# Graph attention layer: the neighbour mask as a 33rd column of the score sums

## The edit

The products get a 33rd column per slot and head. ScalarE writes into it the mask times -1e30 for the 7 neighbour slots of each tile (0 for the long item), and GpSimd writes 0 into the own slot's column once. VectorE's sums run over 33 elements, and its masking operation stays for the long item alone. Before it sums an item VectorE waits for that item's column; before ScalarE writes a column it waits until the sums of the item before are done. The diff, without the views of the product buffer in the second, unused path:

```diff
-        prod = sb("prod", [P, SLOTS, D])
+        prod_rows = sb("prod_rows", [P, SLOTS * H * (DK + 1)])
+        prod = prod_rows[:].rearrange("p (s h e) -> p s h e", h=H, e=DK + 1)
...
             g.memset(gath[:, GATH_RING - 1, NBRS - 1], 0.0).then_inc(gath_zeroed, 1)
+            g.memset(prod[:, SELF, :, DK], 0.0).then_inc(gath_zeroed, 1)
...
-            pool.wait_ge(gath_zeroed, 2)
+            pool.wait_ge(gath_zeroed, 3)
...
+            def mask_column(p):
+                t = tile_of(p)
+                if p >= 1:
+                    act.wait_ge(scores_ready, p + (1 if p > LONG else 0))
+                if t is not None:
+                    act.wait_ge(masks_ready, 1 if t < EARLY else 2 if t < EARLY + 3 else 3)
+                rows = mask[:, t if t is not None else 0]
+                af(prod[:, 0:NBRS, :, DK], rows.unsqueeze(2).to_broadcast([P, NBRS, H]), ACT.Copy,
+                   scale=MASKED if t is not None else 0.0).then_inc(mask_col, 1)
...
             act.wait_ge(h1_shift_ready, 1)
             act.wait_ge(x_mean_ready, 1)
+            act.wait_ge(gath_zeroed, 3)
             for j in range(ITEMS + 2):
                 if 0 <= j - 2 < ITEMS:
                     h1_copy(j - 2)
+                if j < ITEMS:
+                    mask_column(j)
                 if j >= 3:
                     spread_2(j - 3)
...
+            def multiply(first, end, rows_of_keys, rows):
+                return v.tensor_tensor(prod[:, first:end, :, 0:DK], rows_of_keys[:, first:end, 0:D].rearrange("p s (h d) -> p s h d", d=DK),
+                                       rows.rearrange("p (h d) -> p h d", d=DK).unsqueeze(1).to_broadcast([P, end - first, H, DK]), ALU.mult)
+
+            def add_up(first, end, at):
+                return v.tensor_reduce(sc[:, at + first:at + end].rearrange("p s h -> p (s h)"),
+                                       prod[:, first:end].rearrange("p s h e -> p (s h) e"), AX.X, ALU.add)
...
-                        v.tensor_tensor(prod[:, 0:FIRST], gath[:, 0, 0:FIRST, 0:D], rows.unsqueeze(1).to_broadcast([P, FIRST, D]),
-                                        ALU.mult).then_inc(first_products, 1)
+                        multiply(0, FIRST, gath[:, 0], rows).then_inc(first_products, 1)
                         dve.wait_ge(first_products, 1)
-                        v.tensor_reduce(sc[:, 0:FIRST].rearrange("p s h -> p (s h)"),
-                                        prod[:, 0:FIRST].rearrange("p s (h d) -> p (s h) d", d=DK), AX.X, ALU.add)
+                        dve.wait_ge(mask_col, 1)
+                        add_up(0, FIRST, 0)
...
-                v.tensor_reduce(sc[:, a * SLOTS:(a + 1) * SLOTS].rearrange("p s h -> p (s h)"),
-                                prod[:].rearrange("p s (h d) -> p (s h) d", d=DK), AX.X, ALU.add).then_inc(scores_ready, 1)
...
+                dve.wait_ge(mask_col, p + 1)
+                add_up(0, SLOTS, a * SLOTS).then_inc(scores_ready, 1)
...
             def maximum(p):
-                dve.wait_ge(masked_scores, p + 1)
+                if p == LONG:
+                    dve.wait_ge(masked_scores, 1)
+                else:
+                    dve.wait_ge(scores_ready, product_no(p, 0) + 1)
...
                 if now:
-                    mask_scores(j)
+                    if j == LONG:
+                        mask_long_scores()
                     maximum(j)
                     shift(j)
```

More of the change, by code:

```diff
@@ L104, in build @@
         gath = sb("gath", [P, GATH_RING, SLOTS, 2 * D])
-        prod = sb("prod", [P, SLOTS, D])
+        prod_rows = sb("prod_rows", [P, SLOTS * H * (DK + 1)])
+        prod = prod_rows[:].rearrange("p (s h e) -> p s h e", h=H, e=DK + 1)
+        plain_prod = prod_rows[:, 0:SLOTS * D].rearrange("p (s d) -> p s d", d=D)
         pv = sb("pv", [P, 2, SLOTS, D])
@@ L184, in build @@
         d_p = adj_ring[:, 3, 0:N].bitcast(F32)
[L185 to L188, removed]
+        d_k = plain_prod[:, 0:2, :].rearrange("p a (b d) -> p (a b) d", d=DK)
+        d_q = plain_prod[:, 2, 0:DK]
+        d_qt = plain_prod[0:DK, 3, 0:P]
+        d_t = plain_prod[:, 4:6, :].rearrange("p a b -> p (a b)")
         d_ctx = pv[:, 0, 0]
@@ L232, in build @@
         scores_ready = sem("scores_ready")
+        mask_col = sem("mask_col")
         masked_scores = sem("masked_scores")
@@ L1073, in products @@
                         dve.wait_ge(first_gathered, 16 * FIRST)
-                        v.tensor_tensor(prod[:, 0:FIRST], gath[:, 0, 0:FIRST, 0:D], rows.unsqueeze(1).to_broadcast([P, FIRST, D]),
-                                        ALU.mult).then_inc(first_products, 1)
+                        multiply(0, FIRST, gath[:, 0], rows).then_inc(first_products, 1)
                         dve.wait_ge(first_products, 1)
-                        v.tensor_reduce(sc[:, 0:FIRST].rearrange("p s h -> p (s h)"),
-                                        prod[:, 0:FIRST].rearrange("p s (h d) -> p (s h) d", d=DK), AX.X, ALU.add)
+                        dve.wait_ge(mask_col, 1)
+                        add_up(0, FIRST, 0)
                     dve.wait_ge(gathered[r], 16 * (NBRS * (t // GATH_RING + 1) - late))
                     if t == 0:
-                        v.tensor_tensor(prod[:, FIRST:], gath[:, 0, FIRST:, 0:D], rows.unsqueeze(1).to_broadcast([P, SLOTS - FIRST, D]),
-                                        ALU.mult).then_inc(prods_ready, 1)
+                        multiply(FIRST, SLOTS, gath[:, 0], rows).then_inc(prods_ready, 1)
                         return
@@ L1089, in products @@
                     rows = long_q[:]
-                v.tensor_tensor(prod[:], keys(p, a)[:, :, 0:D], rows.unsqueeze(1).to_broadcast([P, SLOTS, D]), ALU.mult).then_inc(prods_ready, 1)
+                multiply(0, SLOTS, keys(p, a), rows).then_inc(prods_ready, 1)
             def product_no(p, a):
@@ L1097, in scores, with mask_long_scores @@
                 if p == 0:
-                    v.tensor_reduce(sc[:, FIRST:SLOTS].rearrange("p s h -> p (s h)"),
-                                    prod[:, FIRST:].rearrange("p s (h d) -> p (s h) d", d=DK), AX.X, ALU.add).then_inc(scores_ready, 1)
+                    add_up(FIRST, SLOTS, 0).then_inc(scores_ready, 1)
                     return
-                v.tensor_reduce(sc[:, a * SLOTS:(a + 1) * SLOTS].rearrange("p s h -> p (s h)"),
-                                prod[:].rearrange("p s (h d) -> p (s h) d", d=DK), AX.X, ALU.add).then_inc(scores_ready, 1)
[L1104 to L1113, removed]
+                dve.wait_ge(mask_col, p + 1)
+                add_up(0, SLOTS, a * SLOTS).then_inc(scores_ready, 1)
+            def mask_long_scores():
+                n = WIDE - 1
+                dve.wait_ge(scores_ready, product_no(LONG, 1) + 1)
+                dve.wait_ge(masks_ready, 4)
+                v.scalar_tensor_tensor(out=sc[:, 0:n], in0=long_mask[:].unsqueeze(2).to_broadcast([P, n, H]), scalar=MASKED,
                                        in1=sc[:, 0:n], op0=ALU.mult, op1=ALU.add).then_inc(masked_scores, 1)
             def maximum(p):
-                dve.wait_ge(masked_scores, p + 1)
+                if p == LONG:
+                    dve.wait_ge(masked_scores, 1)
+                else:
+                    dve.wait_ge(scores_ready, product_no(p, 0) + 1)
                 v.tensor_reduce(mx[:], sc[:, 0:width(p)].rearrange("p s h -> p h s"), AX.X, ALU.max).then_inc(max_ready, 1)
```

## The program it belongs to

```python
mask = adj.astype(jnp.float32) + jnp.eye(n, dtype=jnp.float32)
q = (h @ Wq.T + bq).reshape(n, N_HEADS, D_K)
k = (h @ Wk.T + bk).reshape(n, N_HEADS, D_K)
v = (h @ Wv.T + bv).reshape(n, N_HEADS, D_K)
scores = jnp.einsum('nhd,mhd->hnm', q, k) / jnp.sqrt(jnp.float32(D_K))
scores = jnp.where(mask[None, :, :] == 0, jnp.float32(-1000000000.0), scores)
attn = jax.nn.softmax(scores, axis=-1)
ctx = jnp.einsum('hnm,mhd->nhd', attn, v).reshape(n, D_MODEL)
attn_out = ctx @ Wo.T + bo
h1 = _layer_norm(h + attn_out, ln1_g, ln1_b)
ff = jax.nn.relu(h1 @ W1.T + b1) @ W2.T + b2
```

## Where the time went without the edit

| | |
|---|---|
| median of 3 runs | 297.14 us (295.37 to 302.87) |
| the profiled execution's own time | 296.67 us |
| its span | 294.8 us |
| TensorE busy | 251.3 us (85%) |
| VectorE busy | 229.6 us (78%) |
| ScalarE busy | 160.4 us (54%) |
| GpSimd busy | 168.3 us (57%) |
| mean granted TensorE clock | 0.935 of full speed |

### One profiled run, no edit

The page is one execution under the profiler, slowest core; times in us unless marked ns, Lnnn a source line. Parts: engine busy times, 40 slices in busy tenths (PEclk is TensorE's granted clock), DMA queues, the critical chain, the costliest instruction groups (busy, mean ns, idle before and its releaser), DMA issues.

```text
span 294.8 us, 4759 instructions
## 1 busy us (share of the span) xinstructions
PE 251.3 (85%) x1548; PEld 215.6 (73%) x1548; DVE 229.6 (78%) x343; ACT 160.4 (54%) x474; POOL 168.3 (57%) x155
## 2 busy tenths in 40 slices
PE   1999999957587989889798999899599993899880
PEld 1444478947486979779788999799499992799770
DVE  0796914839899999999999999999989679972111
ACT  1053446632648968777675566556265762365650
POOL 6310037778565767768676778878787778100011
PEclk9999999756669999999999999999889999899997
DMA  7999979999777844335354544474463324100000
GB/s 225 349 400 405 385 258 359 392 377 376 252 246 215 265 125 122 106 100 154 92 144 130 141 126 124 125 239 103 127 184 96 89 55 121 29 1 22 18 18 17
DMA packets 31096, 52.44 MB, mean 178 GB/s; under 512 B 6905, under 2 KB 12669, under 8 KB 30955
## 3 DMA queue, kind: packets, MB, share of 16 engines
q1 hardware_dynamic: 17816, 27.41, 27.5%
q0 software_dynamic: 10528, 19.98, 23.8%
q10 hardware_dynamic: 2726, 4.73, 4.2%
HBM read 60.70 MB, written 6.42 MB: 228 GB/s over the span
## 4 chain that ended last, share of the span: by engine, by line
PE 34%; DVE 22%; issue 19%; POOL 17%; ACT 4%; DMA 3%; POOLq 1%; DVEq 0%; ACTq 0%
PE psum L555 10%; POOL gath L452 10%; POOL adj_ring L452 7%; PE psum L570 5%; DVE sc L1101 5%; DVE prod L1090 5%; PE psum L602 4%; DVE idx L1022 4%; PE psum L620 4%; PE psum L543 4%; PE psum L633 4%; DVE pv L1147 3%; DMA xt<-in_x_t_dram 2%; ACT squares L801 2%; PE psum L579 1%
## 5 line engine op out<-in xcount | busy, mean ns | idle before, releaser
L452 POOL DMA_INDIRECT gath<-kv_table,idx x112 | 133.7, 1193 | 72.5 <-issue 57.4
L633 PE MATMUL psum<-w,hid 128*128 128x256 f32 x272 | 64.6, 390 | 9.8 <-ACT hid L838 9.8
L620 PE MATMUL psum<-h_t,w 128*128 128x128 f32 x544 | 67.3, 276 | 0.9 <-ACT h_t L906 0.9
L620 PEld LDWEIGHTS psum<-h_t,w 128*128 128x128 f32 x544 | 65.1, 192 | 2.1 <-ACT h_t L906 1.1
L633 PEld LDWEIGHTS psum<-w,hid 128*128 128x128 f32 x272 | 51.4, 195 | 17.7 <-ACT hid L838 11.3
L602 PE MATMUL psum<-eye,pv 128*128 128x128 f32 x288 | 38.6, 293 | 15.1 <-DVE pv L1147 15.1
L602 PEld LDWEIGHTS psum<-eye,pv 128*128 128x128 f32 x288 | 35.2, 152 | 17.4 <-issue 11.6
L801 ACT ACTIVATE squares<-adj_ring,minus_half 128x2048 f16<-128x2048 int32 x16 | 32.0, 1998 | 22.7 <-DVE gath L1015 17.9
L838 ACT ACTIVATE hid<-psum,b_fold 128x128 f32<-128x128 f32 x136 | 38.6, 371 | 1.6 <-PE psum L620 1.4
L1101 DVE TENSOR_REDUCE sc<-prod 128x64 f32<-128x2048 f32 x17 | 38.9, 2285 | 0.6
L1147 DVE TENSOR_TENSOR pv<-gath,psum 128x2048 f32<-128x2048 f32 x16 | 36.6, 2287 | 1.5
(11 more groups left out here) (140 smaller groups left out, 289.1 us busy)
## 6 DMA issues: line engine op xcount, KB each, us to landing
adj_ring<-in_adj_dram SPq DMA_DIRECT2D x64, 256.0 KB, 9.8
kv_table<-gath ACTq DMA_DIRECT2D x16, 256.0 KB, 5.7
gath<-kv_table SPq DMA_DIRECT2D x13, 256.0 KB, 3.4
w<-in_w_dram SPq DMA_DIRECT2D x2, 1024.0 KB, 7.0
out_dram<-outs SPq DMA_DIRECT2D x15, 128.0 KB, 3.2
gath<-kv_table,idx POOLq DMA_INDIRECT x112, 3.6
xt<-in_x_t_dram SPq DMA_DIRECT2D x3, 512.0 KB, 9.4
wkvq<-in_w_kvq_dram SPq DMA_DIRECT2D x1, 512.0 KB, 4.8
```

The lines of the kernel that those rows point to most:

```text
L452: pool.indirect_dma_start(dst, None, table, bass.IndirectOffsetOnAxis(ap=ids, axis=0), bounds_check=N - 1, oob_is_err=False).then_inc(done ...
L620: last = mm(bank[FF1_BANK + f // HALF_FB][:, bass.ts(f % HALF_FB, P)], w1[:, k, bass.ts(f, P)], h1_t[:, k], start=f % HALF_FB == 0 and k = ...
L633: last = mm(dst, hid[:, f], w2[:, f], start=False, stop=f == FB - 1, skip_group_check=True)
```

## Measured

Run time went up by 1.8%.

| | before | with the change |
|---|---|---|
| median | 296.97 us (4 runs) | 302.41 us (4 runs) |
| ratio of the times | 1 | 1.0178, 95% interval 1.0106 to 1.0251 |
| the profiled execution's own time | 296.67 us | 302.3 us |
| its span | 294.8 us | 300.6 us |
| VectorE, ScalarE busy | 229.6, 160.4 us | 227.7, 162.6 us |

The change made the kernel slower by 5.4 us of the medians.

The account below looks back on a forecast made before the run. The prediction took ScalarE to set the pace at the start, VectorE's weighing until 156.36 us, then GpSimd's gathers up to the long rows. Its terms, +4.5 - 1.2 = +3.3 us, gave 300.3 us, range 297.5 to 303.3.

Parts of the forecast that it names:

- The cost at the start: At the first item VectorE's first score sum must wait for ScalarE's mask column; exponent sums begin near 69.5 us, +4.5 us.
- The saving: On VectorE in each item: masking (0.22 us) and about 0.03 us of handover go, each sum +0.07 us; net 0.18 us.
- The saving counts while VectorE's weighings pace the gathers: In the gather ring: GpSimd's gathers wait for VectorE's weighing until 156.36 us, six or seven items, -1.2 us.
- Behind that the saving is slack: After 156.36 us GpSimd issues gathers without a pause up to the long rows; VectorE's saving there is slack.
- The chance of 0.84 for a change within 2%: Whole kernel's time: within 2% 0.84, faster by over 2% 0.02, slower by over 2% 0.14.

## Review

### Why the prediction came out as it did

The main cause of the loss is one wait at the start. The change writes the first item's mask column at the head of ScalarE's item loop, behind TensorE's row sums of x and ScalarE's copy of the means, and VectorE's first score sum waits 9.55 us for it. With the column written 8.7 us earlier (54.06 instead of 62.75) and the rest of the change kept, the kernel took 296.31 us instead of 302.41; with only that wait added to the kernel before, and no column at all, it took 303.07 us instead of 296.92.

- **The cost at the start, forecast +4.5 us from VectorE's work that now stands behind the wait: right in mechanism and size.** First weighing 70.37 instead of 65.72 us, +4.65. A look at the wait alone would mislead: the sum starts 10.02 us later, but only 4.65 arrive, mostly since 4.48 us of idle time on VectorE lay in front of the exponent sums; another 0.51 us was a wait for the gather before the second product, and the masking is gone.
- **The saving, forecast 0.18 us per item: measured 0.19.** Turns with a scan went from 11.93 to 11.74 us. The 33rd element cost 2353 - 2285 = 68 ns, forecast 0.07. The Trainium skill, "VectorE: DVE Perf Modes", section on the TRN2 errata, gives (N + 151) cycles at 0.96 GHz for an fp32 tensor_tensor of N elements. As an estimate that is 2291 ns for the products' 2048 elements, measured 2285; carried over to the sum, which is a tensor_reduce over 2112 elements, it is 2357 ns, and the trace agrees with 2353.
- **The saving counts while VectorE's weighings pace the gathers, forecast -1.2 us up to 156 us: right.** The weighing that starts at 153.22 before starts at 156.72, +3.50, so 4.65 - 3.50 = 1.15 us had come back.
- **Behind that the saving is slack: nearly.** At the long item's weighing the delay was +2.93 us, 0.6 less. In between it is GpSimd's gathers that the chain follows. Most of them take 1.00 us to issue, some 2 to 3 us, and most of the 0.6 us came back at two of the long ones (2.83 to 2.64 us, 2.84 to 2.64). The last row block of the long item was issued 1.7 us later than before (241.66 against 239.98) and took 4.46 us instead of 3.26 to land, but its own issue took 2.22 us instead of 1.00; the block before it had taken 2.23 and now 1.00. From the end of the issue to landing it is 2.24 against 2.26 us, so the landing was no slower. Why the long issues got shorter was not tried.
- **The step that is missing is TensorE's clock behind the long item.** The forecast's sum ended with +3.3 us and took all that follows to move with the first weighing. In the profile it came to +2.93 us at the long item's weighing and then 2.80 us more, because its 32 slot sums, the transposes that add its weighed values, ran mostly at a granted clock of 0.50, in 6.49 instead of 3.69 us. In one execution with TensorE's gap before them filled by unused transposes the clock stayed at 1.00 and they took 3.68 us; the times of that kernel (median 300.5 us, mean of ten 301.07) do not show clearly that it is faster than the changed one (302.41, mean of four 301.87). That the lower clock cost 2.80 us in the profiled execution is shown; that the gap brought it about is likely and not shown.

So the forecast of 300.3 us was 2.1 us low: direction, main cause and range held. The term for the clock was absent, and that the range reached far enough up to hold it was not worked out from anything. The chance of 0.84 for a change within 2% fits the ratio of 1.0178, but its interval reaches over 2%.

What stays open is how far the late start makes the clock fall late. Of the four kernels with TensorE's gap open, the two profiled with the late start had slow slot sums (6.49 and 5.67 us) and the two without had fast ones (3.69 each); but of the changed kernel's four runs three had 302.3 to 303.1 us at a mean clock of 0.911 to 0.914, and one 299.6 us at 0.922, which suggests that the same program can end either way. The kernel before varies as much, from 295.03 to 302.97 us over 19 runs, at mean clocks from 0.942 to 0.905. No trace shows in which stretch those other runs lost their time.

### What to carry to other kernels

When an operation is moved from a busy engine to an idle one, the place in the idle engine's program counts more than its duration: ask, for the first item as for the steady state, what that engine waits for ahead of it, and write down what stands behind the new wait. Here a saving of 0.19 us a turn could not pay for one wait of 9.55 us in front of the loop, of which 4.65 us reached the first weighing; with the column written ahead of that wait no loss was measured (296.31 against 296.92 us). And where a delay moves a stretch in which TensorE has idle time just before a run of dependent matmuls, add the price of that run at the lower clock to the upper end of the range.

### What the runs showed of the hardware

The granted clock made the same instructions of the same size differ by a factor of 1.75: 32 transposes of 128 x 128 took 3.69 us at 1.00 and 6.49 us mostly at 0.50, and 32 one-column products 3.90 us and, wholly at 0.50, 6.82 us. In the kernel before, TensorE paused for 4.67 us up to 249.85, the clock fell to 0.50 near 250 us and was at 1.00 again from 254 us on, before the slot sums began at 255.39; in the changed kernel a shorter pause of 3.42 us ended at 252.78, and the clock fell only near 254 us, with TensorE at work again, and stayed at 0.50 until about 264. So the longer pause was not the dearer one: what counted was how long the clock stayed down and which work stood there. The Trainium skill, "TensorE: Matmul & The Clock Gate", section "What's actually happening", says that one kernel shows different numbers of matmuls at the lower clock from run to run. The runs agree as far as they go: over 19 executions of the kernel before, the mean granted clock lay between 0.905 and 0.942.

Products written in rows of 33 with one element left out took 2285 ns for 2048 elements, against 2284 ns without gaps.
